# Cross-attention and expert kernel: GpSimd's work reordered, and k and v by five products from chunks of 128 and 64 context rows

**Trace summary.** The page is one execution under the profiler, slowest core; times in us unless marked ns, Lnnn a source line. Parts: engine busy times, 40 slices in busy tenths (PEclk is TensorE's granted clock), DMA queues, the critical chain, the costliest instruction groups (busy, mean ns, idle before and its releaser), DMA issues.

```text
span 758.6 us, 22693 instructions
## 1 busy us (share of the span) xinstructions
PE 705.3 (93%) x7282; PEld 593.1 (78%) x7283; DVE 590.3 (78%) x1423; ACT 451.9 (60%) x913; POOL 359.1 (47%) x297
## 2 busy tenths in 40 slices
PE   8778989898989899979999999999899999999994
PEld 6646676766666667878889989888889888889884
DVE  5788898989898988987678787777677767777763
ACT  3769888888888888877655533433434323333421
POOL 3487546777778686545226413322223053322333
PEclk9999999999999999989999999999999999999998
DMA  8754443636372727775235523345333843323313
GB/s 216 218 117 129 130 117 97 205 89 212 86 216 65 210 71 210 216 237 162 44 50 171 97 41 58 49 105 154 100 44 52 257 60 52 50 48 42 56 18 39
DMA packets 69300, 86.98 MB, mean 115 GB/s; under 512 B 7776, under 2 KB 62304, under 8 KB 69024
## 3 DMA queue, kind: packets, MB, share of 16 engines
q1 hardware_dynamic: 55696, 67.63, 31.8%
q0 software_dynamic: 13520, 18.23, 14.5%
HBM read 44.25 MB, written 29.00 MB: 97 GB/s over the span
## 4 chain that ended last, share of the span: by engine, by line
PE 51%; DVE 16%; ACT 9%; issue 9%; POOL 7%; DMA 5%; DVEq 1%; SPq 0%; ACTq 0%; POOLq 0%
PE psum L1059 46%; DVE neg_max L1661 3%; DVE arena L1531 2%; POOL arena L741 2%; ACT arena L910 2%; DMA rows_r<-expert_rows 2%; ACT arena L928 2%; PE psum L1082 2%; PE psum L1195 1%; PE psum L1145 1%; POOL expert_rows L733 1%; DMA acc_rows<-v_y,y_idx 1%; DVE arena L1565 1%; DMA out<-v_y,y_idx 1%; DVEq L387 1%
## 5 line engine op out<-in xcount | busy, mean ns | idle before, releaser
L986 ACT ACTIVATE late<-psum,b_s 128x256 f32<-128x256 f32 (+1 forms) x320 | 125.1, 451 | 140.3 <-PE psum L1059 140.2
L1059 PE MATMUL psum<-arena,late 128*128 x1728 | 194.6, 273 | 0.7 <-issue 0.4
L1059 PE MATMUL psum<-v_z,w_hi 128*128 128x256 f16 (+1 forms) x1248 | 186.3, 262 | 4.3 <-DVE v_z L1695 4.0
L1059 PEld LDWEIGHTS psum<-arena,late 128*128 128x128 f16 x1728 | 168.8, 98 | 20.6 <-issue 1.4
L1059 PE MATMUL psum<-v_z,w_lo 128*128 128x256 f16 x496 | 135.2, 273 | 0.0
L804 POOL DMA_INDIRECT acc_rows<-v_y,y_idx x40 | 65.1, 1627 | 148.1 <-DVE v_y L1742 124.1
L1059 PEld LDWEIGHTS psum<-v_z,w_hi 128*128 x1248 | 116.1, 98 | 17.7 <-issue 6.2
L1716 DVE TENSOR_TENSOR late<-late 128x512 f16<-128x512 f32 x144 | 98.8, 693 | 8.3 <-ACT late L999 4.5
L804 POOL DMA_INDIRECT out<-v_y,y_idx x30 | 47.5, 1585 | 111.4 <-DVE v_y L1742 67.3
L910 ACT ACTIVATE arena<-psum,neg_max 128x512 f32<-128x512 f32 x128 | 88.5, 692 | 12.4 <-DVE neg_max L1661 12.4
L1661 DVE TENSOR_REDUCE neg_max<-psum 128x1 f32<-128x512 f32 x128 | 87.0, 681 | 3.9 <-PE psum L1059 2.9
(11 more groups left out here) (242 smaller groups left out, 1179.8 us busy)
## 6 DMA issues: line engine op xcount, KB each, us to landing
arena<-arena SPq DMA_DIRECT2D x92, 128.0 KB, 2.4
rows_r<-expert_rows SPq DMA_DIRECT2D x32, 260.0 KB
stage<-in_w1T SPq DMA_DIRECT2D x16, 512.0 KB, 6.1
arena<-in_x SPq DMA_DIRECT2D x8, 512.0 KB, 4.2
late<-in_x SPq DMA_DIRECT2D x8, 512.0 KB, 4.9
late<-in_w2T SPq DMA_DIRECT2D x8, 512.0 KB, 5.5
acc_rows<-late SPq DMA_DIRECT2D x8, 512.0 KB, 3.2
stage<-in_w2T SPq DMA_DIRECT2D x8, 512.0 KB, 6.3
```

The costliest lines, as they stand in the source:

```text
L986: last = act.activation(hid[:, m, cols], bank_h[m][:, cols], ACT.Gelu, bias=b1_s[:, bass.ds(e * HC + 2 * m + i, 1)], scale=1.0 / W_SCALE)
L1059: last = pe.matmul(dst, a, b_, start=start and i == 0, stop=stop and i == len(pairs) - 1)
```

**Old kernel.**

- median of 3 runs: 761.09 us (757.75 to 761.23)
- profiled execution, its own time: 760.34 us
- span of its profile: 758.6 us
- TensorE (PE) busy: 705.3 us, 93%
- VectorE (DVE) busy: 590.3 us, 78%
- ScalarE (ACT) busy: 451.9 us, 60%
- GpSimd (POOL) busy: 359.1 us, 47%

**Computes.**

```python
def attention(q, kv):                      # kv: (8, 512, 192), d 256, 4 heads of 64
    qp = q @ Wq.T
    kp = kv @ Wk.T                         # contraction over the 192 context features
    vp = kv @ Wv.T
    scores = einsum('bhqd,bhkd->bhqk', split(qp), split(kp)) * 64 ** -0.5
    return merge(softmax(scores) @ split(vp)) @ Wo.T + bo

x = x + tanh(g_xattn) * attention(layernorm(x), ctx_768)
z = layernorm(x)
# 8 experts, top 2 of a softmax router; h = gelu(ln_e(z) @ W1.T + b1); y = h @ W2.T + b2
x = x + tanh(g_ffn) * sum_of_top2(gates, y)
```

**Change tried.**

- The 192 context rows lie as a chunk of 128 and a chunk of 64, and the 64 are loaded twice, to partitions 0 to 63 and 64 to 127 of the second chunk. In partitions 0 to 63 of `ctx_hi` the high part is then replaced by the remainder. So one matmul over 128 partitions gives lo*hi and hi*hi of the 64 rows at once, and one over 64 partitions gives hi*lo: five products in place of six. The weights of k and v are loaded in the same way.
- The loads of ctx, of Wk and of Wv are three each in place of one; the remainder of ctx is two instructions in place of one (64 and 128 partitions by 512 elements, where it was 96 by 1024).
- GpSimd's list for a batch: the residual comes ahead of the ctx remainder, the two xT remainders stand between the scalings of w1, and the scatter, which stood whole at the end, is done in two halves, one ahead of the zT remainders and one at the end.

```diff
--- before.py
+++ after.py
...
@@ -110,7 +109,7 @@
         x_in = take(NT_TOK * D * 4).rearrange("p (j d) -> p j d", j=NT_TOK)
         ctx_in = take(2 * S * 4).rearrange("p (c s) -> p c s", c=2)
         ctx_hi = take(2 * S * 2, F16).rearrange("p (c s) -> p c s", c=2)
-        ctx_lo = take(2 * S * 2, F16).rearrange("p (c s) -> p c s", c=2)
+        ctx_lo = take(2 * S * 2, F16).rearrange("p (c s) -> p c s", c=2)[:, 0, :]
         xT_hi = take(DC * S * 2, F16).rearrange("p (c s) -> p c s", c=DC)
         xT_lo = take(DC * S * 2, F16).rearrange("p (c s) -> p c s", c=DC)
         BEFORE_QK = used[0]
...
@@ -142,8 +141,8 @@
         stage = [sb(f"stage{i}", [P, H]) for i in range(2)]
         wqo = sb("wqo", [P, 4 * DC * D], F16)
         wq_hi, wq_lo, wo_hi, wo_lo = [wqo[:, i * DC * D:(i + 1) * DC * D].rearrange("p (c n) -> p c n", c=DC) for i in range(4)]
-        wk_hi, wk_lo = sb("wk_hi", [KVP, 2, D], F16), sb("wk_lo", [KVP, 2, D], F16)
-        wv_hi, wv_lo = sb("wv_hi", [KVP, 2, D], F16), sb("wv_lo", [KVP, 2, D], F16)
+        wk_hi, wk_lo = sb("wk_hi", [P, 2, D], F16), sb("wk_lo", [P, 2, D], F16)
+        wv_hi, wv_lo = sb("wv_hi", [P, 2, D], F16), sb("wv_lo", [P, 2, D], F16)
         z_next = [wqo[:, i * DC * TILE:(i + 1) * DC * TILE].rearrange("p (c n) -> p c n", c=DC) for i in range(2)]
         w2_stage = [stage[0][:, :], stage[1][:, :], late[:, 0:1024], late[:, 1024:2048]]
         w2_first = [late[:, 2048:3072], zr_stage]
...
@@ -442,7 +441,11 @@
         def proj_stage(name):
 
             at = 0 if name in "kq" else 2 * D
-            return (stage[1], KVP, slice(at, at + 2 * D)) if name in "kv" else (stage[0], P, slice(at, at + 2 * D))
+            return stage[1 if name in "kv" else 0], slice(at, at + 2 * D)
+
+        def stacked_parts(dst, src):
+
+            return [(dst[:, 0, :], src[0:P, :])] + [(dst[i * KV2:(i + 1) * KV2, 1, :], src[P:P + KV2, :]) for i in range(2)]
 
         def rows_sent_by(b):
 
...
@@ -455,11 +458,14 @@
         @block.sync
         def _(sp):
             sp.dma_start(x_in, x_v[0]).then_inc(x_loaded, 16)
-            sp.dma_start(ctx_in[0:KVP], ctx_v[0]).then_inc(ctx_loaded, 16)
+            for dst, src in stacked_parts(ctx_in, ctxT[0]):
+                sp.dma_start(dst, src).then_inc(ctx_loaded, 16)
 
             for name, w in (("k", WkT), ("q", WqT), ("v", WvT), ("o", WoT)):
-                buffer, rows, cols = proj_stage(name)
-                sp.dma_start(buffer[0:rows, cols].rearrange("p (c n) -> p c n", c=2), w.rearrange("(c p) n -> p c n", p=rows)).then_inc(proj_in[name], 16)
+                buffer, cols = proj_stage(name)
+                chunks = buffer[:, cols].rearrange("p (c n) -> p c n", c=2)
+                for dst, src in stacked_parts(chunks, w) if name in "kv" else [(chunks, w.rearrange("(c p) n -> p c n", p=P))]:
+                    sp.dma_start(dst, src).then_inc(proj_in[name], 16)
             sp.dma_start(gx[:, :], bc(g_xattn, P)).then_inc(small_in, 16)
             sp.dma_start(gf[:, :], bc(g_ffn, P)).then_inc(small_in, 16)
             sp.dma_start(tanh_bo[:, :], bc(bo, P)).then_inc(small_in, 16)
...
@@ -480,7 +486,8 @@
                     sp.wait_ge(ctx_hi_done, b + 1)
                     sp.wait_ge(ctx_lo_done, b + 1)
                     settle(sp)
-                    sp.dma_start(ctx_in[0:KVP], ctx_v[b + 1]).then_inc(ctx_loaded, 16)
+                    for dst, src in stacked_parts(ctx_in, ctxT[b + 1]):
+                        sp.dma_start(dst, src).then_inc(ctx_loaded, 16)
                 final = b == B - 1
                 for n in w1_pieces(b)[:2]:
                     load_w1(n)
...
@@ -692,7 +699,8 @@
 
             def ctx_low(b):
                 pool.wait_ge(ctx_hi_done, b + 1)
-                pool.tensor_tensor(ctx_lo[0:KVP], ctx_in[0:KVP], ctx_hi[0:KVP], ALU.subtract).then_inc(ctx_lo_done, 1)
+                pool.tensor_tensor(ctx_hi[0:KV2, 1, :], ctx_in[0:KV2, 1, :], ctx_hi[0:KV2, 1, :], ALU.subtract)
+                pool.tensor_tensor(ctx_lo, ctx_in[:, 0, :], ctx_hi[:, 0, :], ALU.subtract).then_inc(ctx_lo_done, 1)
 
             def residual(b):
 
...
@@ -747,42 +755,43 @@
             scale_of_x(1)
 
             def batch(b, par):
-                final = b == B - 1
-                if not final:
+                final, pieces = b == B - 1, w1_pieces(b)
+                if b > 1:
+                    pool.wait_ge(rows_ready, b - 1)
+                    residual(b - 1)
+                if final:
+                    scatter(b - 2, (0,))
+                else:
                     ctx_low(b + 1)
                     if b == 0:
                         pool.wait_ge(gates_done, 1)
                         residual(0)
-                    if b > 1:
-                        residual(b - 1)
-                else:
-                    residual(b - 1)
-                    scatter(b - 2, (0,))
-                for n in w1_pieces(b)[:2]:
-                    w1_scale(n, n % 2)
+                xT, zT = ([step for step in steps_of(b) if step.kind == kind] for kind in ("xT", "zT"))
+                for n in range(2):
+                    if not final:
+                        w1_scale(pieces[n], n)
+                        turned_low(xT[n])
                 if b > 0:
                     scale_of_z(b - 1)
-                for step in steps_of(b):
-                    if step.kind == "xT":
-                        turned_low(step)
                 if final:
                     scatter(b - 2, (1,))
-                for n in w1_pieces(b)[:2]:
+                for n in pieces[:2]:
                     w1_low(n, n % 2)
                 if b == B - 2:
                     pool.wait_ge(pv_mm, b * UNITS)
                     pool.memset(v_last[:, :, :, HD:HDS], 1.0).then_inc(values_one, 1)
-                for n in w1_pieces(b)[2:]:
+                for n in pieces[2:]:
                     w1_scale(n, n % 2)
-                for step in steps_of(b):
-                    if step.kind == "zT":
-                        turned_low(step)
+                if b > 1 and not final:
+                    scatter(b - 2, (0,))
+                for step in zT:
+                    turned_low(step)
                 if b + X_AHEAD < B:
                     scale_of_x(b + X_AHEAD)
-                for n in w1_pieces(b)[2:]:
+                for n in pieces[2:]:
                     w1_low(n, n % 2)
                 if b > 1 and not final:
-                    scatter(b - 2)
+                    scatter(b - 2, (1,))
 
             over_batches(pool, batch)
             residual(B - 1)
...
@@ -831,11 +840,11 @@
         @block.scalar
         def _(act):
             def ctx_high(b):
-                act.wait_ge(ctx_loaded, 16 * (b + 1))
+                act.wait_ge(ctx_loaded, 48 * (b + 1))
 
                 if not (isinstance(b, int) and b == 0):
                     act.wait_ge(side_mm, (b - 1) * 16 if not isinstance(b, int) else max((b - 1) * 16, 8))
-                act.activation(ctx_hi[0:KVP], ctx_in[0:KVP], ACT.Copy).then_inc(ctx_hi_done, 1)
+                act.activation(ctx_hi[:, :, :], ctx_in[:, :, :], ACT.Copy).then_inc(ctx_hi_done, 1)
 
             def side(step, b, par):
 
...
@@ -1083,21 +1092,19 @@
                 elif kind in ("q", "k"):
                     if step.name == "k0":
                         pe.wait_ge(ctx_lo_done, b + 1)
+                    cols, pairs = slice(c * P, (c + 1) * P), []
                     if kind == "q":
-                        w, a, rows = (wq_hi, wq_lo), (xT_hi, xT_lo), P
+                        for k in range(2):
+                            pairs += three(wq_hi[:, k, cols], wq_lo[:, k, cols], xT_hi[:, k, :], xT_lo[:, k, :])
                     else:
-                        w, a, rows = (wk_hi, wk_lo), (ctx_hi, ctx_lo), KVP
-                    pairs = []
-                    for k in range(2):
-                        cols = slice(c * P, (c + 1) * P)
-                        pairs += three(w[0][:, k, cols], w[1][:, k, cols], a[0][0:rows, k, :], a[1][0:rows, k, :])
+                        pairs += three(wk_hi[:, 0, cols], wk_lo[:, 0, cols], ctx_hi[:, 0, :], ctx_lo)
+                        pairs += [(wk_hi[:, 1, cols], ctx_hi[:, 1, :]), (wk_lo[KV2:P, 1, cols], ctx_hi[KV2:P, 1, :])]
                     last = products(dst, pairs)
                 elif kind == "v":
                     for i in range(2):
                         toks = slice((2 * c + i) * P, (2 * c + i + 1) * P)
-                        pairs = []
-                        for k in range(2):
-                            pairs += three(ctx_hi[0:KVP, k, toks], ctx_lo[0:KVP, k, toks], wv_hi[:, k, :], wv_lo[:, k, :])
+                        pairs = three(ctx_hi[:, 0, toks], ctx_lo[:, toks], wv_hi[:, 0, :], wv_lo[:, 0, :])
+                        pairs += [(ctx_hi[:, 1, toks], wv_hi[:, 1, :]), (ctx_hi[KV2:P, 1, toks], wv_lo[KV2:P, 1, :])]
                         last = products(dst[:, i * D:(i + 1) * D], pairs)
```

(16 more changed lines are left out.)

**Outcome.** Change in run time: -0.37%.

| | before | after |
|---|---|---|
| median | 760.77 us (7 runs) | 758.39 us (7 runs, 755.83 to 759.01) |
| ratio | | 0.9963, 95% interval 0.9947 to 0.9979 |
| span of the profiled execution | 758.6 us | 757.2 us |
| matmuls | 7282 | 7234 |
| TensorE busy | 705.3 us | 710.0 us |

The account below looks back on a forecast made before the run. TensorE's in-order queue was taken to bound the attention stage, with VectorE and ScalarE close behind. Products 6.1 us plus stalls 4.5 us gave at most 10.6; less a fifth and 0.5 us, 8 us: 753.0 us, range 748.5 to 758.0.

Parts of the forecast that it names:

- products times their spacing: TensorE, k and v: two of k's and four of v's matmuls dropped, 0.87 us per batch, 6.1 us in seven passes.
- The order of GpSimd's work: GpSimd's xT remainders between the w1 scalings, done some 5 us earlier: six q0 stalls of 0.75 us go, 4.5 us.
- The part of the scatter put ahead of the zT remainders: GpSimd: half the scatter may delay the zT remainders by a microsecond or so, which the later logits absorb.
- The discount for VectorE and ScalarE: Attention stage: a fifth taken off the 10.6 us sum, as ScalarE and VectorE then end more of the waits.
- The other way that the prediction named: Rival: ScalarE and VectorE set each unit's pace, freed time becomes waits, 761 us; same was given 0.16, slower 0.04.
- The start, the last batch and the rest: Ahead of the first batch: 0.5 us taken off for the longer start; the expert stage untouched.
- the larger loads: Pass ahead of the first batch: bound by its loads, which grow; 0.5 us taken off for the longer start.

**Why the prediction was wrong.**

**The main cause.** The gain came out at 2.4 us (760.77 to 758.39, ratio 0.9963 with 0.9947 to 0.9979) instead of 8, and 758.39 lies just outside the range that ended at 758.0, because the five products brought nothing. With the five products alone the kernel took 764.54 us, 0.5% more than before; with GpSimd's new order alone it took 755.76 us, 0.7% less. The fifth product runs over 64 partitions among matmuls over 128, and its weight load, and the load after it, aren't hidden under the matmul ahead: start to start it is 0.31 us on either side instead of 0.215 in k, and about 0.21 instead of 0.11 in v. With the fifth product spread over all 128 partitions, zeros in the added ones and nothing else changed in its columns or count, each output of k fell from 1.28 to 1.08 us and each pair of outputs of v from 1.50 to 1.10; the kernel took 754.82 us, which can't be told from the 755.76 with the new order alone. The lengths of the steps show the cause, and the whole times agree with it.

**The step that failed: products times their spacing.** A batch has two k steps, of six matmuls each before and five after, and two v steps, of twelve before and ten after. The prediction took 0.217 us for each of k's dropped matmuls and 0.110 for each of v's, 0.87 us a batch, 6.1 us in seven batches. The prices were right for matmuls like their neighbours, but the change also turned one of the five that stay into another kind. What it measured: k step -0.02 us, v step +0.18, so 0.32 us more work a batch, of which 0.20 reached the batch (with the order already new, 38.13 us a batch became 38.33). By that the term should have been about +1.4 us in seven batches, an estimate, and not -6.1.

The Trainium skill bears on this. TensorEngine Tiling (Array Packing), section When to Use Tiling, puts a contraction of 64 under 2x row tiling, and its section Key Properties says "Mode switching requires drain". The traces fit that: loads over 96 and 128 partitions are hidden, those beside a change between 128 and 64 are not, and about 0.1 us is lost at each change. Whether it is a drain of the engine or a load that can't go ahead under the running matmul, they don't tell apart.

**The order of GpSimd's work: right, and larger than said.** The prediction removed six stalls of 0.75 us, 4.5 us, in which the first matmuls of q (q0) waited for GpSimd's remainder of x. All six went. Each had cost 0.91 us, not 0.75, since the idle time that the profile shows begins only at the modelled end of the matmul ahead, while the next could have started earlier: the scores ahead of q0 started at 239.24 us and take 0.43 us from start to start, so q0 could have started at 239.67 and did at 240.58. An undisturbed batch agrees: 39.03 us before, 38.13 with the new order alone. Six times 0.91 is 5.5 us; with the new order alone the whole kernel gained 0.7%, 4.7 us by the medians of that comparison. The part of the scatter put ahead of the zT remainders delayed nothing that TensorE waited for.

**The discount for VectorE and ScalarE: a fifth was too little where time was really freed.** With the fifth product over all 128 partitions, 1.2 us a batch were freed against the full change and 0.47 kept on average; against six products with the new order 0.88 were freed (k 1.30 to 1.08 us, v 1.32 to 1.10, two steps each), and a batch went from 38.13 to 37.86 us, which keeps about a third. Part of the rest shows as waits, on the copies that place q (0.70 and 0.73 us in two batches) and on the routing mask (5.2 us in 60 to 300 us instead of 3.4). This isn't what made the forecast fail, but it would have cost more than half of that term even with products of equal price. The other way that the prediction named, freed time turning into waits on VectorE and ScalarE, isn't what happened to the full change: TensorE's waits on their attention rows were 7.0 and 3.3 us before and 6.9 and 4.0 after.

**The start, the last batch and the rest: said to cost 0.5 us, and they gave back 2.3 us in the profiles.** The six batches between the first and the seventh routing mask gained 3.75 us, the span only 1.4. The mask of the first batch was ready at 101.95 us, 0.68 us later than before (101.27), the last batch took 1.03 us longer and what follows it 0.6. The cause of these stays open. The five profiles with five products had the first mask at 101.57 to 104.70 us and the two with six at 101.06 and 101.27, so the products may have a part in it; the start was not taken apart further. The reason that the prediction gave, the larger loads, isn't shown: TensorE waited 1.86 us for the ctx remainder ahead of the first k, but 1.82 us also with the new order alone, whose loads are those of before, and xT then started at 13.27 us, against 13.33 before.

What the profiles show besides is more time at the lower clock, 1.2 GHz: the mean granted clock was 0.985 over the span instead of 0.992. At the start there are two stretches of a few microseconds, at about 28 and 52 us (a granted clock of 0.80 in 25 to 30 us and 0.69 in 50 to 55, where both were 1.00 before). They can't be put down to one part of the change: the kernel with the new order alone had both (0.78 and 0.67), and so had the kernel with the products alone, a little later (0.69 in 30 to 35 us, 0.80 in 55 to 60). Filling the 1.86 us with warming matmuls left the first in place. In the last batch the lower clock began earlier (0.68 in 330 to 335 us, where it was 1.00); that batch took 47.38 us in this profile and 46.35 before, and 46.3 to 47.8 us in the profiles of the experiments. Among 19 executions of the kernel before, the nine with a mean granted clock of 0.990 or more had a median of 760.0 us and the ten below it 762.0, and six of the seven executions of the full change were below. So a microsecond or two of the missing gain may be the clock's. What decides whether these stretches come was not settled.

**What to carry to other kernels.**

Count a matmul by its form, not only by its columns: one over 64 partitions among matmuls over 128 costs about 0.1 us more on each of its two sides, which ate up nearly a whole product of 512 columns in k, and more than one of 256 columns in v. When rows are stacked to save a product, keep all matmuls of the group at full height and fill with zeros, which cost nothing in the steps (k 1.08 us instead of 1.28). Then see what reaches the end: here a batch kept about a third of the 0.88 us that five products at full height freed, and the whole kernel no more than the spread. And try the parts of a change by themselves: the new order of GpSimd's work was a gain of 0.7% and the five products a loss of 0.5%.

**What the runs showed of the hardware.**

- A weight load over 96 partitions was hidden like one over 128; one over 64 was not, at partition 0 as at 64, and neither was the 128-partition load behind it.
- A stall that the profile gives as 0.75 us of idle time was worth 0.90 us a batch when it went (39.03 to 38.13 us), as the matmul behind it started 0.91 us later than it could have.
- In the kernel after, the granted clock fell to half for about 3 us at a time, in stretches that followed waits of TensorE of 1 to 2 us (1.16 us ahead of 28.25, 2.11 ahead of 51.73), while in the kernel before waits as long (1.17 and 2.11 us) were followed by full clock.
